# A graph kernel's second half: ranking comparisons on ScalarE, records scattered without a copy, more gather slots

### Which function is being tuned?

```python
def layer(h, efeat, src, dst, W1, b1, W2, b2, W3, b3):       # 50000 nodes and edges, 128 wide
    m = (h[src] + efeat) @ W1 + b1
    score = sum(h[dst] * m, -1)
    w = softmax of score over the edges with the same dst
    neigh = segment_sum(w * m, dst)
    self_msg = where(deg == 0, h @ W3 + b3, h @ W2 + b2)
    return leaky(self_msg + neigh)

def support(x, edge_w, edge_row, edge_col):                   # called with row = src, col = dst
    pn = max(norm(x), 1e-15)
    x_tangent = artanh(pn) / pn * x
    s = segment_sum(edge_w[:, None] * x_tangent[edge_col], edge_row)
    un = max(norm(s), 1e-15)
    y = tanh(un) / un * s
    return y scaled down to a norm of at most 0.996

x = layernorm(x + layer(layer(x, ...), ...))
x = layernorm(x + support(x, edge_weight, src, dst))
```

### Which lines change?

In the ranking ScalarE writes the one-hot, in two instructions: the distance `|block - column|` and then `relu(1 - distance)`. The records are scattered from where they lie, without the copy to `rec4`, and each block has its own column of `pos`; the cast to integers is made for four blocks at a time, and 16 scatters may be in flight where eight could. In the support there are eight gather slots in place of four, groups are fetched and cast 16 blocks earlier, and the offsets (`places`) and the weights are computed for two blocks in one instruction.

```diff
-    SLOTS = 8
+    QUAD = 4
+    FLYING = 16
...
-        posf = sb("posf", [P, SLOTS], F32)
-        pos = sb("pos", [P, SLOTS], I32)
-        rec4 = sb("rec4", [P, SLOTS, 4], F32)
+        posf = sb("posf", [P, KC], F32)
+        pos = sb("pos", [P, KC], I32)
+        far = sb("far", [P, 2, nc_b], BF16)
+        picked = sb("picked", [P, 2, nc_b], F32)
...
-                for q in range(KC // SLOTS):
-                    for j in range(SLOTS):
-
-                        pool.wait_ge(s_pos, q * SLOTS + (j + 1))
-                        wait_apart(pool, s_rec, q * SLOTS + (j + 1))
-                        pool.indirect_dma_start(
-                            out=d["src", "recs"], out_offset=bass.IndirectOffsetOnAxis(ap=pos[:, j:j + 1], axis=0),
-                            in_=rec4[:, j, :], in_offset=None, bounds_check=last_row, oob_is_err=False,
-                        ).then_inc(s_sc[j], 16)
...
+                for n in range(KC):
+                    if n % QUAD == 0:
+                        pool.wait_ge(s_pos, n // QUAD + 1)
+                    if n >= FLYING:
+                        wait_apart(pool, s_sc[n % FLYING], 16 * (n // FLYING))
+                    pool.indirect_dma_start(
+                        out=d["src", "recs"], out_offset=bass.IndirectOffsetOnAxis(ap=pos[:, n:n + 1], axis=0),
+                        in_=recs[:, n, :], in_offset=None, bounds_check=last_row, oob_is_err=False,
+                    ).then_inc(s_sc[n % FLYING], 16)
...
-                def position(n):
-                    j = n.slot % SLOTS
-                    if n.exists(SLOTS):
-
-                        dve.wait_ge(s_sc[j], n.dma_count(1, slots=SLOTS))
-                    dve.wait_ge(s_rank, n.count(3))
-                    V.tensor_copy(pos[:, j:j + 1], posf[:, j:j + 1]).then_inc(s_pos, 1)
-                    V.tensor_copy(rec4[:, j, :], recs[:, bass.ds(n.number, 1), :].rearrange("p a b -> p (a b)")).then_inc(s_rec, 1)
...
+                def positions(n):
+
+                    dve.wait_ge(s_rank, n.count())
+                    V.tensor_copy(pos[:, n.number - QUAD + 1:n.number + 1], posf[:, n.number - QUAD + 1:n.number + 1]).then_inc(s_pos, 1)
...
                     if n.exists():
                         rank(n)
-                        onehot(n + 2)
...
                         pe.wait_ge(s_oh, q * 4 + (j + 1))
-                        pe.wait_ge(s_rank, q * 4 + (j + 1))
+                        if q * 4 + j >= 2:
+                            pe.wait_ge(s_rank, q * 4 + (j - 1))
...
+                def distance(n):
+
+                    if n.exists(2):
+                        act.wait_ge(s_oh, n.count(-1))
+                    A.activation(far[:, n.slot % 2, :], consts["iota_16"][:, 0:nc_b], ACT.Abs, scale=-1.0,
+                                 bias=blk[:, n.number:n.number + 1]).then_inc(s_far, 1)
+
+                def onehot(n):
+
+                    act.wait_ge(s_far, n.count())
+                    if n.number == 0:
+                        act.wait_ge(s_clear, 1)
+                    if n.exists(2):
+
+                        act.wait_ge(s_cnt, n.count(-1))
+                    A.activation(oh[:, n.slot % 4, 0:nc_b], far[:, n.slot % 2, :], ACT.Relu, scale=-1.0, bias=1.0).then_inc(s_oh, 1)
...
                 def body(n):
+                    if (n + 3).exists():
+                        distance(n + 3)
+                    if (n + 2).exists():
+                        onehot(n + 2)
                     for step, i, after in steps:
...
-    GET, INDEX, PUT, WINDOW = 21, 18, 10, 5
+    GSLOTS = 8
+    GET, INDEX, PUT, WINDOW = 37, 34, 11, 6
...
-                    dve.wait_ge(s_rec[k], m.dma_count(slots=UN))
-                    V.tensor_scalar(loc[:, k, :], rec[:, k, :, 0], block_row[:, bass.ds(m.number * SH, 1)], None, ALU.subtract).then_inc(s_loc, 1)
+                    for h in range(2):
+                        dve.wait_ge(s_rec[k + h], m.dma_count(slots=UN))
+                    column = m.number * SH
+                    V.tensor_tensor(loc[:, k:k + 2, :], rec[:, k:k + 2, :, 0],
+                                    block_row[:, column:column + 2 * SH:SH].unsqueeze(2).to_broadcast([P, 2, SJ]), ALU.subtract).then_inc(s_loc, 2)
...
-                    V.tensor_tensor(wf[:, k, :], rec[:, k, :, 2], xg[:, k, :, P], ALU.mult).then_inc(s_wf, 1)
+                    for h in range(2):
+                        dve.wait_ge(s_xg[k + h], n.dma_count(slots=UN))
+
+                    V.tensor_tensor(wf[:, k:k + 2, :], rec[:, k:k + 2, :, 2], xg[:, k:k + 2, :, P], ALU.mult).then_inc(s_wf, 2)
```

More of the change, by code:

```diff
@@ L546, in scatter_src_and_rows @@
     RING = 2 * GR
-    SLOTS = 8
+    QUAD = 4
+    FLYING = 16
     TP, TG = 106, 8
     assert (KC - KC % GR) * P + TP * TG == N
-    off, blk, recs, bank, oh, scr = (t[n] for n in ("off", "blk", "recs", "bank", "oh", "scr"))
+    off, blk, recs, bank, oh = (t[n] for n in ("off", "blk", "recs", "bank", "oh"))
     iota_b, below, notbelow, onesb, onesf = (consts[n] for n in ("iota_b", "below", "notbelow", "onesb", "onesf"))
@@ L565, in scatter_src_and_rows @@
         nrm = sb("nrm", [P, 2, 2, GR], F32)
-        s_oh, s_cnt, s_rank, s_pos, s_rec = (sem(n) for n in ("oh", "cnt", "rank", "pos", "rec"))
-        s_sc = [sem(f"sc{i}") for i in range(SLOTS)]
+        s_oh, s_cnt, s_rank, s_pos = (sem(n) for n in ("oh", "cnt", "rank", "pos"))
+        s_clear, s_far = sem("clear"), sem("far")
+        s_sc = [sem(f"sc{i}") for i in range(FLYING)]
         s_ina, s_inb, s_st = ([sem(f"{n}{k}") for k in range(2)] for n in ("ina", "inb", "st"))
@@ L591, in _ @@
                 last_row = pool.to_reg(EPAD - 1)
-                for q in range(KC // SLOTS):
-                    for j in range(SLOTS):
-                        pool.wait_ge(s_pos, q * SLOTS + (j + 1))
-                        wait_apart(pool, s_rec, q * SLOTS + (j + 1))
-                        pool.indirect_dma_start(
-                            out=d["src", "recs"], out_offset=bass.IndirectOffsetOnAxis(ap=pos[:, j:j + 1], axis=0),
-                            in_=rec4[:, j, :], in_offset=None, bounds_check=last_row, oob_is_err=False,
-                        ).then_inc(s_sc[j], 16)
-                for j in range(SLOTS):
-                    pool.wait_ge(s_sc[j], 16 * (KC // SLOTS))
+                for n in range(KC):
[7 more added lines that the diff above has]
+                    ).then_inc(s_sc[n % FLYING], 16)
+                for j in range(FLYING):
+                    pool.wait_ge(s_sc[j], 16 * len(range(j, KC, FLYING)))
             @block.sync
@@ L634, in _ @@
                 V = nc.vector
-                def onehot(n):
-                    V.tensor_scalar(oh[:, n.slot % 4, 0:nc_b], consts["iota_16"][:, 0:nc_b], blk[:, bass.ds(n.number, 1)], None,
-                                    ALU.is_equal).then_inc(s_oh, 1)
                 def rank(n):
                     dve.wait_ge(s_cnt, n.count())
-                    j = n.slot % SLOTS
-                    V.scalar_tensor_tensor(scr[:, 0:nc_b], iota_b[:, 0:nc_b], blk[:, bass.ds(n.number, 1)],
+                    if n.exists(2):
+                        dve.wait_ge(s_rank, n.count(-1))
+                    V.scalar_tensor_tensor(picked[:, n.slot % 2, :], iota_b[:, 0:nc_b], blk[:, n.number:n.number + 1],
                                            bank[n.slot % 2][:, 0:nc_b], ALU.is_equal, ALU.mult,
-                                           accum_out=posf[:, j:j + 1]).then_inc(s_rank, 1)
-                def position(n):
-                    j = n.slot % SLOTS
-                    if n.exists(SLOTS):
-                        dve.wait_ge(s_sc[j], n.dma_count(1, slots=SLOTS))
-                    dve.wait_ge(s_rank, n.count(3))
-                    V.tensor_copy(pos[:, j:j + 1], posf[:, j:j + 1]).then_inc(s_pos, 1)
-                    V.tensor_copy(rec4[:, j, :], recs[:, bass.ds(n.number, 1), :].rearrange("p a b -> p (a b)")).then_inc(s_rec, 1)
+                                           accum_out=posf[:, n.number:n.number + 1]).then_inc(s_rank, 1)
+                def positions(n):
+                    dve.wait_ge(s_rank, n.count())
+                    V.tensor_copy(pos[:, n.number - QUAD + 1:n.number + 1], posf[:, n.number - QUAD + 1:n.number + 1]).then_inc(s_pos, 1)
                 def part(first, i, parts):
@@ L746, in body @@
                         before += links
-                    if n.exists():
-                        position(n)
+                    if n.exists() and n.number % QUAD == QUAD - 1:
+                        positions(n)
                 V.memset(a[:, :, :, P + 1:XW], 0.0)
[L751 to L754, removed]
+                V.memset(oh[:, :, :], 0.0).then_inc(s_clear, 1)
                 turns(dve, body, 0, GR - KC % GR)
@@ L800, in body @@
                             step(first, i)
-                turns(act, body, 0, GR - KC % GR)
+                turns(act, body, 3, GR - KC % GR)
```

(13 more changed lines are left out.)

### Where does the old version spend its time?

How to read it: one execution, slowest core, us unless ns; L and a number is a source line. 1 busy time by engine, 2 the same in 40 slices (tenths; PEclk the granted TensorE clock), 3 DMA queues, 4 the chain that set the end, 5 groups by cost and what they waited for, 6 DMA issues and landing times. The chain is left out here.

```text
span 3300.1 us, 74384 instructions
## 1 busy us (share of the span) xinstructions
PE 2295.8 (70%) x16370; PEld 1917.0 (58%) x16370; DVE 2736.5 (83%) x14060; ACT 1275.2 (39%) x5090; POOL 2121.7 (64%) x2385
## 2 busy tenths in 40 slices
PE   2699999999867999999989344444441565555542
PEld 1488888888746888888878211111120554554541
DVE  6399999999964998999988679999992597878877
ACT  0345444444424444544444013312330244453535
POOL 1888777777328888887880057777775776666630
PEclk9999999999988999999999655555555777787766
DMA  1688888888637888888875153344322778687764
GB/s 37 182 242 237 230 232 230 233 238 239 164 96 213 235 237 236 241 231 238 239 217 144 34 181 121 122 150 156 122 90 77 198 188 223 187 227 197 208 174 114
DMA packets 601941, 607.18 MB, mean 184 GB/s; under 512 B 115571, under 2 KB 544805, under 8 KB 595355
## 3 DMA queue, kind: packets, MB, share of 16 engines
q1 hardware_dynamic: 548826, 523.48, 54.1%
q0 software_dynamic: 52672, 78.97, 10.0%
HBM read 419.48 MB, written 182.65 MB: 182 GB/s over the span
## 5 line engine op out<-in xcount | busy, mean ns | idle before, releaser
L1967 PE MATMUL r_p<-r_xg,r_A 128*128 128x128 f32 x2352 | 393.3, 337 | 369.4 <-DVE r_A L1839 369.3
L1800 POOL DMA_INDIRECT r_xa<-xtab,r_idx x392 | 450.1, 1148 | 240.5 <-issue 112.5
L1967 PEld LDWEIGHTS r_p<-r_xg,r_A 128*128 128x128 f32 x2352 | 362.3, 243 | 400.6 <-DVE r_A L1839 400.3
L597 POOL DMA_INDIRECT src_sorted<-p_rec,p_pos x392 | 408.8, 1043 | 241.0 <-DVE p_rec L655 161.4
L1289 POOL DMA_INDIRECT q_hs<-h,q_idx x392 | 429.8, 1096 | 198.4 <-DMA q_idx<-in_src_dram 130.2
L1565 PE MATMUL q_pX<-q_hb,q_onehot 128*96 128x128 f32 x3128 | 487.5, 279 | 65.7 <-DVE q_prod L1348 62.5
L1399 DVE TENSOR_SCALAR q_A<-iota_n,q_place,q_acol 96x128 f32<-96x128 f32 x1564 | 518.6, 382 | 0.0
L1289 POOL DMA_INDIRECT q_hs<-in_x_dram,q_idx x392 | 409.6, 1045 | 156.8 <-DMA q_idx<-in_src_dram 90.2
L1586 PE MATMUL q_pO<-q_m,q_A 97*128 97x128 f32 (+1 forms) x3128 | 482.6, 276 | 0.0
L1580 PE MATMUL q_pO<-q_w,q_hT 128*128 128x256 f32 x1564 | 475.0, 386 | 2.5 <-DVE q_pre L1406 1.3
L1472 ACT COPY q_mt<-q_pM 128x128 f32<-128x128 f32 (+1 forms) x784 | 208.6, 266 | 683.8 <-PE q_pM L1553 677.7
(11 more groups left out here) (274 smaller groups left out, 4928.9 us busy)
## 6 DMA issues: line engine op xcount, KB each, us to landing
q_m<-g SPq DMA_DIRECT2D x782, 96.0 KB
h<-q_o SPq DMA_DIRECT2D x194, 256.0 KB
q_eg<-in_edge_attr_dram SPq DMA_DIRECT2D x96, 512.0 KB
g<-q_mt SPq DMA_DIRECT2D x96, 512.0 KB
r_xg<-xs SPq DMA_DIRECT2D x196, 198.0 KB
q_rows<-rows SPq DMA_DIRECT2D x196, 192.0 KB
xtab<-p_a SPq DMA_DIRECT2D x12, 2112.0 KB
xs<-r_xa SPq DMA_DIRECT2D x48, 528.0 KB
```

The costliest lines, as they stand in the source:

```text
L597: pool.indirect_dma_start(out=d["src", "recs"], out_offset=bass.IndirectOffsetOnAxis(ap=pos[:, j:j + 1], axis=0), in_=rec4[:, j, :], in_of ...
L1800: pool.indirect_dma_start(out=xa[0:p, r, c, :], out_offset=None, in_=xtab, in_offset=bass.IndirectOffsetOnAxis(ap=idx[0:p, r, c:c + 1], ax ...
L1967: last = nc.tensor.matmul(pR[k][:, h * P:(h + 1) * P], A[:, k, j, h * P:(h + 1) * P], xg[:, k, j, 0:P], start=(j == 0), stop=(j == SJ - 1))
```

### What were the times without the change?

| what | value |
|---|---|
| median of the timed runs | 3289.81 us |
| the profiled execution, its time and its span | 3301.86 us, 3300.1 us |
| VectorE busy, whole span | 2736.5 us (83%) |
| GpSimd busy | 2121.7 us (64%) |
| ScalarE busy | 1275.2 us (39%) |
| TensorE busy | 2295.8 us (70%) |
| the 392 scatters of the ranking, first and last start | 1915.7 us, 2488.5 us |
| VectorE busy from 2300 to 2400 us | 92.30 us |
| DMA busy share, 3000 to 3100 us | 0.81 |

### Faster or slower?

The edit saved 1.1% of the run time.

The changed kernel takes 3249.23 us (median of four runs, 3245.21 to 3256.94) against 3288.29 us for the kernel before; the ratio is 0.9886, 95% interval 0.9862 to 0.9910. That is 39 us faster. 58 us had been forecast, and 3249 lies inside the range of 3188 to 3275.

What follows compares the result with a forecast made beforehand. VectorE's order of work was taken to bind the ranking and, as busiest engine with holes in its order, the last stage. Gains of 5 us in the ranking and 53 us in the last stage sum to 58 us, giving 3232 us, range 3188 to 3275.

Steps and rivals of the forecast that it cites:

- both of its terms: Ranking stage 5 us less, and last stage (support) 53 us less, taken from 58 us counted there.
- That ScalarE delays the one-hots: Ranking: ScalarE's eight consecutive full turns take about 2.05 us each; one-hots two blocks ahead are too few to hide it.
- The loss in a group: Ranking, 32 blocks: eight ScalarE turns take 16.5 us against some 11 us of VectorE's work, losing 5 to 6 us.
- The sum of the ranking, 5 us: Whole ranking stage, with scatter slot waits gone: 5 us less expected, between 30 less and 25 more.
- waits for scatter slots: Ranking: the scatter's slot waits would be gone, counted within the stage's 5 us without a size of their own.
- The gain term: Ranking, VectorE without comparison, record copy and three of four casts: about 0.25 us a block, 8 us a group.
- The support, 53 us: Last stage: 40 us from the opened ring and 18 us from pairs, of which 53 us were taken.
- VectorE's hole: Last stage: 52 us waiting for records behind SyncE's slow gathers; eight slots and longer lead should recover 40 us.
- Two blocks in one instruction, 18 us: Last stage: pairs save one small VectorE instruction a block, 0.09 us each, 18 us over 196 blocks.
- The total: Whole kernel: 58 us less, to 3232 us, range 3188 to 3275; chance of faster 0.86.
- a slower side: Ranking grows by 60 us while DMA contention leaves 30 us gain in the last stage: 3320 us; chance of slower 0.09.

### Why was the prediction right in sign and range, and wrong in both of its terms?

The main cause of the measured gain, 39 us (3288.29 to 3249.23), is the ranking loop, which sorts the edges' records block by block: of the 53 us between the two traces 30 are there, and with that part of the change alone the kernel took 3268.1 us against 3297.3, 29 us less. Within that loop the gain comes from the uncopied records, the fewer casts and the scatters that no longer hold VectorE up (16.7 us of 400 before, none after). The comparisons that make the one-hots cost time on ScalarE. With the comparison put back on VectorE and all else kept, the stage from first to last scatter fell from 542.6 to 521.4 us and the kernel took 0.9809 of the time before, where the changed one takes 0.9886.

**That ScalarE delays the one-hots: right.** The loop works in groups of 32 turns, one for each block. The prediction put the eight turns in which ScalarE also normalises four rows at 2.05 us each; they take 2.15, and 2.38 with the logarithms. It said that one-hots made only two blocks ahead cannot hide this. They do not: VectorE waits 74.2 of 400 us for TensorE in the changed kernel, up to 2.0 us at a time, and 6.1 us with the comparison back on VectorE. The first of the eight turns are hidden behind VectorE's own work; four picks in a group wait over 1.5 us. The loss in a group was put at 5 to 6 us and is 7.0. The Trainium skill, in "ScalarE: Activation LUTs", section "Rules for kernel authors", says of relu and other simple operations: "Use VectorE, not ScalarE". The runs agree here, where the second of ScalarE's two passes is a relu: records of 458 and 361 ns stand for one VectorE record of 301 ns, and the kernel with the one on VectorE is the faster.

**The sum of the ranking, 5 us: wrong, 30 were measured.** The step that failed is the last one, from a group to the stage. The terms given were a gain of 8 us and a loss of 5 to 6 us in a group, which leaves 2 to 3; the stage has 392 / 32 = 12.25 groups, so these terms alone give 25 to 37 us. The waits for scatter slots come on top, and the forecast named them without a figure: 2.0 us a group in the trace of the kernel before. The figure of 5 does not follow from these terms. Measured, a group fell by 2.6 us, and 2.6 times 12.25 is 32. The gain term was a little small, 9.6 us instead of 8 (5.1 us from 47.0 to 41.9 us a group with the comparison on VectorE, and 4.5 us that ScalarE's comparisons save in turns 0 to 22), and the larger loss cancels that.

**The support, 53 us: wrong, 21 in the trace and less in the times.** The support is the last stage, which gathers and sums. The step that failed was that eight gather slots in place of four and 16 more blocks of lead would close VectorE's hole, 52 us of waiting for records whose indices it casts. The hole was read as SyncE being held by slow gathers, but over those same 600 us SyncE never waits for a gather in the kernel before. It is a 16 KB load of records issued behind a 2 MB load: the issue takes 6.82 us, and the cast stood three blocks behind its load in both kernels, so 44.5 us stayed. When the cast was made four blocks later that wait vanished and 49.8 us of waiting for the large load itself came up; the stage fell by only 6.5 us. GpSimd's wait for indices, 100.4 us, did fall to 37.0, and the gathers ended 66 us sooner relative to their start (595.8 instead of 661.7), but the end of the gathers does not set the end: the time from the last gather to the end of the kernel grew from 121.6 to 171.0 us.

**Two blocks in one instruction, 18 us: too much.** With the offsets and weights computed block by block again, the support took 798.1 us in the trace in place of 790.2, so the pairs are worth 8 us, and the times don't resolve it (0.9891 of the time before against 0.9886).

**The total.** That 58 us lay near the 53 us between the traces was luck: a term 25 us too small stood beside one 32 us too large. Against the timed 39 us it is 19 us too much, within the range. The forecast named a slower side, with 60 us lost in the ranking; nothing like it happened.

What stays open: by ratios the ranking's part alone gives 0.9906 and the whole change 0.9886, which leaves 7 us for the support where its trace has 21, with intervals of 0.25% on either ratio (8 us). The split between slots and pairs rests on single traces. The copy left out, the casts by four and the 16 scatters in flight weren't run apart from each other. Whether one-hots made more than two blocks ahead would hide ScalarE's full turns wasn't run either.

### What carries over to other kernels?

Before you move work to an engine that is idle on average, lay its busy turns beside the loop's and compare with how many blocks ahead its result is made: ScalarE was 39% busy, but with the comparisons eight turns of 32 were full, and with two blocks of lead VectorE stood waiting in several of them. When a wait is to be removed, read in the issuing engine's timeline what stands ahead of the awaited transfer; here a longer ring didn't help a small load that was issued behind a large one. And multiply a gain per group out to the stage before you write the sum.

### What had not been expected of the hardware

A 16 KB load issued on SyncE right behind a 2 MB one held the queue for 5.96 to 8.91 us at each of 19 such places in the traces before and after (elsewhere 0.31 to 0.47 us, once 1.29), so it also delayed every issue after it. The 6 KB load of a window's records was held alike where it came next, for 4.56, 10.19 and 11.60 us. Scatters from GpSimd follow each other every 1.27 to 1.28 us (0.97 us and a gap of 0.30) even with the records uncopied and 16 in flight; with the comparison on VectorE this nearly bounds the ranking, as GpSimd then waits only 10.1 us of 400 for positions.
